# The first norm of three stages made one stage earlier, one residual carried over, and a two-row bf16 matmul widened to 128 rows

### What does this kernel compute?

```python
x = x + _layernorm(_L0_attn_ref(_layernorm(x), ...))   # 32 query heads, 8 key heads of 64
x = x + _layernorm(_L0_ffn_ref(_layernorm(x), ...))    # 8 experts of 176, the best 2 weighted, and a shared part of 352
x = x + _layernorm(_L1_attn_ref(_layernorm(x), ...))   # latent attention, 16 heads, latent width 64, rope width 64
x = x + _layernorm(_L1_ffn_ref(_layernorm(x), ...))    # gated, 1024 wide
# the attention of layer 1:
scores = jnp.einsum('bqhd,bkhd->bhqk', q, k) * scale   # causal
attn = softmax(jnp.where(mask, scores, min), axis=-1)
out = jnp.einsum('bhqk,bkhd->bqhd', attn, v).reshape(B, S, N_HEADS * V_DIM) @ Wo
# _layernorm: (x - mean) / sqrt(var + 1e-5)
```

### What was edited?

Four things are changed. (1) The attention stages make the norm of sequence 0 for the feed forward behind them, and f0 makes it for a1, in their final section (`next_center`, `next_norm`), on the same tiles `x[0]`, into a buffer that both stages share; the stages behind leave out their own. (2) In the prologue of a feed forward the transposes come ahead of the first weights. (3) f0 leaves its last output transposed but not normed in `yT` (`y_kept`), and a1 norms and adds it during its first sequence (`f_center`, `f_residual`). (4) In a1 `minus_one` and `mrow` are used over all 128 rows: rows from 2 on of `minus_one` are zero.

```diff
@@ feed_forward_steps
         if tiles[0] == 0:
-            opening("center")
+            opening("xT")
             add("weights", 0)
-            opening("norm")
-            opening("xT")
             add("c_recip")
@@
             beside(t, 4)
+            if moe and tiles[-1] == nt - 1 and t in (8, 9):
+                add("next_center" if t == 8 else "next_norm")
             if t >= 1:
                 add("high", t - 1)
@@
             down(nt - 1)
-            leaving("yT")
-            leaving("y_center")
-            leaving("residual")
+            if moe:
+                for c in range(2):
+                    add("y_kept", c, ring=True)
+            else:
+                leaving("yT")
+                leaving("y_center")
+                leaving("residual")
@@ feed_forward
-        xn = m.sb("xn", [P, TT, D])
+        xn = const["xn"]
@@
+            dve.sem_inc(xn_ready, 1)
@@
+                    if kind == "next_center":
+                        norm.statistics(nc, dve, x_of(0), NSEQ)
+                    if kind == "next_norm":
+                        norm.rstd_ready(dve, NSEQ)
+                        for j, tile in enumerate(x_of(0)):
+                            norm.apply(nc, xn[:, j, :], tile, j)
@@
-                    if kind == "c_yT":
+                    if kind in ("c_yT", "y_kept"):
                         c, = args
@@ SLOTS: (False, 3) and (True, 1)
+        "next": [11, 12.5],
@@ attention_steps, beside
         elif has_next:
             place("early", early())
+        else:
+            place("next", [lambda: add("next_center"), lambda: add("next_norm")])
+        if latent and p == 1 and not has_prev:
+            place("y_rest", [lambda: add("f_center"), lambda: add("f_residual")])
@@ attention
-        rot = m.sb("rot", [P, TT, RW])
-        xnt = at(rot, 0, (D, TT), (1, D))
+        rot = m.sb("rot", [P, TT, RW]) if latent else w["rot"]
+        xnt = w["xn"][:] if latent else at(rot, 0, (D, TT), (1, D))
@@
                         if latent:
-                            nc.gpsimd.memset(w["minus_one"][0:MROWS], -1.0)
-                            nc.gpsimd.memset(w["mask_row"][:, 0:3 * P], 0.0).then_inc(set_up, 1)
+                            nc.gpsimd.memset(w["minus_one"][:], 0.0).then_inc(q_moved, 1)
+                            nc.gpsimd.memset(w["mask_row"][:, 0:3 * P], 0.0)
+                            nc.gpsimd.memset(mrow[:], 0.0)
+                            pool.wait_ge(q_moved, 1)
+                            nc.gpsimd.memset(w["minus_one"][0:MROWS], -1.0).then_inc(set_up, 1)
@@
-                    if kind == "center":
+                    if kind == "center" and not (latent and steps is prologue):
@@
+                    if kind == "next_center":
+                        norm.statistics(nc, dve, tiles_of(0), NSEQ)
+                    if kind == "next_norm":
+                        norm.rstd_ready(dve, NSEQ)
+                        for j, tile in enumerate(tiles_of(0)):
+                            norm.apply(nc, xnt[:, j, :], tile, j)
+                    if kind == "f_center":
+                        norm_y.statistics(nc, dve, [addend[:, j, :] for j in range(TT)], -1)
-                    if kind == "norm":
+                    if kind == "norm" and not (latent and steps is prologue):
@@
-                    if kind == "residual":
-                        done = b - args[0]
+                    if kind in ("residual", "f_residual"):
+                        done = b - args[0] if kind == "residual" else -1
@@
                             terms = [(keyh[:, kv, kt], qs[0]), (keyl[:, kv, kt], qs[0]), (keyh[:, kv, kt], qs[1]),
-                                     (w["minus_one"][0:MROWS], shift[0:MROWS])]
+                                     (w["minus_one"][:], shift)]
```

More of the change, by code:

```diff
@@ L526, in section @@
                         norm.power(nc, pool, n)
+                    if kind == "next_center":
+                        norm.power(nc, pool, NSEQ)
                     if kind == "y_center":
@@ L686, in section @@
                                                 ALU.add).then_inc(misc_free, 1)
-                    if kind == "c_yT":
+                    if kind in ("c_yT", "y_kept"):
                         c, = args
                         if c == 1:
-                            banks = [last_item(steps, s + 1, "c_yT", c) for c in range(2)]
+                            banks = [last_item(steps, s + 1, kind, c) for c in range(2)]
                             for c in range(2):
@@ L828, in section @@
                         ins.then_inc(dn_done, 1)
-                    if kind == "yT":
+                    if kind in ("yT", "y_kept"):
                         c, = args
@@ L1375, in section @@
                         norm.power(nc, pool, nx)
+                    if kind == "next_center":
+                        norm.power(nc, pool, NSEQ)
+                    if kind == "f_center":
+                        norm_y.power(nc, pool, -1)
                     if kind == "topT" and not latent:
@@ L1497, in _ @@
             dve.sem_inc(misc_free, 4)
+            if latent:
+                dve.sem_inc(xn_ready, 1)
             dve.sem_inc(scaled, RSLOTS)
@@ L1697, in section @@
                         ins.then_inc(y_normed, 1)
-                        dve.wait_ge(y_normed, 2 * done + 1)
-                        for j, tile in enumerate(tiles_of(done)):
+                        dve.wait_ge(y_normed, 2 * done + (3 if latent else 1))
+                        for j, tile in enumerate(tiles_of(done if kind == "residual" else NSEQ - 1)):
                             ins = nc.vector.tensor_tensor(tile, tile, addend[:, j, :], ALU.add)
                         ins.then_inc(y_normed, 1)
-                        dve.wait_ge(y_normed, 2 * done + 2)
+                        dve.wait_ge(y_normed, 2 * done + (4 if latent else 2))
                         nc.vector.memset(pause[:, 1:2], 0.0)
@@ L2103, in build_program @@
         m0 = Names(nc, layer0, "layer0")
-        const0 = dict(const, mask_row=m0.sb("mask_row", [P, 4 * P], BF16), kcos=m0.sb("kcos", [P, TT, 32]), ksin=m0.sb("ksin", [P, TT, 64]))
+        rot = m0.sb("rot", [P, TT, HPAIR * HD0])
+        const0 = dict(const, rot=rot, mask_row=m0.sb("mask_row", [P, 4 * P], BF16), kcos=m0.sb("kcos", [P, TT, 32]), ksin=m0.sb("ksin", [P, TT, 64]))
         attention0(nc, a, x, const0, carried, 0)
         layer0.close()
+        const["xn"] = m.sb("xn", [P, TT, D])
         lent = lent_memory(nc, ctx, a, carried)
```

### Where does the old version spend its time?

One profiled execution on the slowest core, in us unless ns is written; L12 is line 12 of the kernel. 1 busy time (PEld: TensorE's weight loads), 2 busy tenths in 40 slices (PEclk: granted clock), 3 DMA queues, 4 the chain that ended last, 5 costly groups with the idle time before them and its releaser, 6 DMA issues. The chain is left out here.

```text
span 2061.3 us, 28331 instructions
## 1 busy us (share of the span) xinstructions
PE 1873.2 (91%) x8031; PEld 1332.1 (65%) x8031; DVE 1303.4 (63%) x3086; ACT 1111.2 (54%) x2102; POOL 905.4 (44%) x755
## 2 busy tenths in 40 slices
PE   5889989989899989986899997899999999997997
PEld 3666666666666666664677786666666666664776
DVE  5666666767667666763686755656556556644665
ACT  3686667777677667765333322265465455554231
POOL 3576646676577657764000000255345345442000
PEclk9899999999999999998999997899999999998999
DMA  2011101111111011012300021000000000002000
GB/s 98 22 33 38 33 28 52 43 33 32 45 43 43 28 41 40 33 32 74 98 9 1 0 82 46 1 2 22 7 18 22 12 12 21 23 11 78 16 21 20
DMA packets 37755, 67.41 MB, mean 33 GB/s; under 512 B 13808, under 2 KB 16496, under 8 KB 37104
## 3 DMA queue, kind: packets, MB, share of 16 engines
q1 hardware_dynamic: 37616, 65.77, 10.1%
HBM read 62.46 MB, written 2.88 MB: 32 GB/s over the span
## 5 line engine op out<-in xcount | busy, mean ns | idle before, releaser
L1403 POOL TENSOR_TENSOR a_probs_l<-a_probs,a_probs_h 128x512 fp32r<-128x512 f32 x320 | 429.9, 1350 | 272.6 <-ACT a_probs L1474 164.6
L1403 POOL TENSOR_TENSOR lent_high<-a_probs,lent_high 128x512 fp32r<-128x512 f32 x160 | 207.4, 1296 | 276.6 <-ACT a_probs L1474 157.2
L1474 ACT ACTIVATE a_probs<-a_score 128x512 f32<-128x512 f32 x480 | 286.2, 596 | 16.1 <-POOL lent_high L1403 12.5
L1472 ACT ACTIVATE a_probs_h<-a_score 128x512 fp32r<-128x512 f32 x320 | 191.9, 600 | 188.9 <-PE a_score L1841 185.0
L561 ACT ACTIVATE f_sg<-f_gate 128x512 f32<-128x512 f32 x88 | 52.6, 598 | 272.0 <-PE f_gate L742 271.8
L1398 POOL TENSOR_TENSOR a_rot<-a_rot,a_crossed 128x512 f32<-128x512 f32 (+2 forms) x160 | 156.1, 979 | 92.2 <-DVE a_crossed L1591 91.7
L1472 ACT ACTIVATE lent_high<-a_score 128x512 fp32r<-128x512 f32 x160 | 95.7, 598 | 178.6 <-PE a_score L1841 177.0
L1635 DVE CUSTOM_DVE_ANT_0 a_misc<-a_misc,layer_mask_row 128x384 f32<-128x384 f32 (+1 forms) x256 | 154.4, 645 | 27.3 <-PE a_misc L1810 21.7
L1841 PE MATMUL a_score<-a_qa,a_keyh 128*128 128x512 f32 x320 | 137.2, 429 | 34.3 <-ACT a_probs L1474 29.9
L1810 PE MATMUL a_misc<-a_keyh,a_qa 128*128 128x512 f32 (+3 forms) x512 | 159.9, 393 | 7.9 <-DVE a_mcol L1635 7.8
L1483 ACT ACTIVATE a_drow<-a_pv 1x512 f32<-1x512 f32 x192 | 113.0, 589 | 99.7 <-PE a_pv L1854 96.0
(11 more groups left out here) (247 smaller groups left out, 4646.2 us busy)
## 6 DMA issues: line engine op xcount, KB each, us to landing
a_rtile<-a_recips SPq DMA_DIRECT2D x120, 128.0 KB, 2.8
f_stage<-in_f_weights SPq DMA_DIRECT2D x22, 384.0 KB, 3.4
a_wq_raw<-in_a_query SPq DMA_DIRECT2D x16, 512.0 KB, 3.6
t_wo<-in_a_out SPq DMA_DIRECT2D x16, 512.0 KB, 3.5
t_wo<-a_recips SPq DMA_DIRECT2D x56, 128.0 KB, 2.8
a_rowsums<-a_drow SPq DMA_DIRECT2D x192, 2.0 KB
t_out<-a_recips SPq DMA_DIRECT2D x4, 512.0 KB, 6.0
t_out<-in_a_wo SPq DMA_DIRECT2D x1, 2048.0 KB, 8.4
```

The lines of the kernel that those rows point to most:

```text
L1403: nc.gpsimd.tensor_tensor(probs_l[:, i % 2, :], probs[:, i % WHOLE, :], probs_h[:, i % 3, :].bitcast(F32), ALU.subtract).then_inc(lows_rea ...
L1472: nc.scalar.activation(probs_h[:, i % 3, :], score[i % 2][:], ACT.Exp, scale=scale)
L1474: nc.scalar.activation(probs[:, i % WHOLE, :], score[i % 2][:], ACT.Exp, scale=scale).then_inc(probs_ready, 1)
```

### How long did it take before?

| what | before |
|---|---|
| time, median of 3 runs (lowest, highest) | 2072.84 us (2062.93, 2075.6) |
| profiled execution: its own time, its span | 2063.07 us, 2061.3 us |
| mean granted TensorE clock | 0.965 |
| TensorE matmuls busy, weight loads busy | 1873.2 us (91%), 1332.1 us (65%) |
| VectorE, ScalarE, GpSimd busy | 1303.4 us (63%), 1111.2 us (54%), 905.4 us (44%) |
| second exponential of a unit, `a_probs` on ScalarE, mean | 596 ns |
| subtraction of a unit in a1, `lent_high` on GpSimd, mean | 1296 ns |
| units of a1, first and last matmul with `minus_one` | 160, at 1328.5 us and 1875.8 us |
| window 1560 to 1870 us (a1): TensorE busy, granted clock | 297.85 us of 310, 0.99 |

### What was predicted before the run?

TensorE was taken to bound the kernel where the change acts, waiting for others at three stages' fronts. The widened matmul's 30 us and the fronts' 16 made 2073 - 46, about 2027 us, in 2009 to 2049.

### Faster or slower?

Change in run time: -1.7%.

| what | before | after |
|---|---|---|
| time, median of 4 runs each (lowest, highest) | 2068.42 us (2062.93, 2075.6) | 2032.87 us (2031.53, 2040.33) |
| ratio to before, 95% interval | | 0.9833 (0.9807 to 0.9859) |
| profiled execution: its own time, its span | 2063.07 us, 2061.3 us | 2040.33 us, 2038.5 us |
| TensorE matmuls busy | 1873.2 us | 1851.9 us |
| VectorE, ScalarE, GpSimd busy | 1303.4, 1111.2, 905.4 us | 1318.4, 1112.7, 906.6 us |

The change took 35.5 us off the median, 1.7%. The profiled execution after is the slowest of its four and that before is close to the fastest of its own, so the two spans lie only 22.8 us apart.

The account below looks back on a forecast made before the run.

Parts of the forecast that it names:

- What a two-row matmul costs: Layer 1's attention units: the two-row maxima matmul costs about 0.29 us, 0.19 on diagonal units; 28 + 12 = 40 us.
- How much of the 40 us reaches the end: Layer 1's attention: 30 us of the widened matmul's 40 were taken as the gain in time.
- such units can't shrink: Layer 1's attention: 1.91 us units without side work stay, as second exponential (0.60) and GpSimd subtraction (1.30) form a loop.
- The fronts: Starts of three stages: about 5 us off each feed forward, 8 to 9 off the second attention; 18, 16 taken.
- That the VectorE work of the moved norms lies in slack: Stage ends, where the norms are now made: the moved VectorE work costs no time; no size given.
- The strongest way to the other side: ScalarE-GpSimd loop holds every unit, late weights hold feed forwards: only 10 us won, 2063 us; within 1% had chance 0.07.

### Why the time fell to 2033 and not to 2027

The change won 35.5 us (2068.4 to 2032.9, ratio 0.9833, 0.9807 to 0.9859); 46 were forecast, with 2009 to 2049 us as the range. The time misses by 6 us and the gain by 10, as the forecast started from 2073 us, the median of three runs of the kernel before, and four give 2068; that the time misses by less is luck. The main cause is the widened matmul: on the kernel before, with nothing else changed, it took 20.3 us off, and the 160 units of layer 1's attention (each 4 heads x 128 queries x 128 keys) shrank from 547.4 to 525.7 us. The earlier norms, the transposes ahead of the weights and the carried residual give about as much: the changed kernel with two rows put back took 2044.8 us, 0.9% under the kernel before.

- What a two-row matmul costs was priced from the distances of matmul starts, at 0.29 us in a plain unit and 0.19 in a diagonal one, which has the causal mask's matmul too, 40 us over 160 units. That held: the four matmuls that took 1.21 us take 0.92. With 64 rows in place of 128 the matmul starts 0.32 us after the one in front, as with two, and the units take 545.4 us, so the cost doesn't grow as the rows get fewer than 64; a 65-row fp32 matmul in layer 0's attention starts 0.24 us after the one in front and the next one 0.23 us behind it, so it has none. The Trainium skill says in TensorEngine Tiling (Array Packing), Key Properties, that a change of the array's tiling mode drains TensorE; the trace fits that, with 0.1 us ahead of a matmul of 2 or 64 rows and 0.09 to 0.2 behind it. No run shows whether it is such a drain or only the next weight load, which starts 0.31 us after a two-row matmul's start and 0.01 us after that of one with 128 rows.
- How much of the 40 us reaches the end is the step that was mis-sized: 30 were taken and 19 to 22 came by the traces (18.6 before against after, 20.1 and 21.7 with that one edit alone; the times of these two edits differ by 11.9 and 20.3 us). The ten were taken off because ScalarE's second exponential (0.60 us) and GpSimd's subtraction (1.30 us) share a buffer, so that units of 1.91 us without side work (projections, transposes and output placed between) couldn't shrink. The subtraction does hold the units back: with half of it left out, the 128-row kernel's units are 31.5 us shorter than the two-row kernel's instead of 20.1, and the shortest distance of two second exponentials, 1.97 us before and after the change, is 1.44. But that such units can't shrink was wrong for single ones: of the 13 that lasted under 1.95 us on TensorE, seven went from 1.91 to 1.61 us, and only the six near the stage's end took longer, 2.05 us or more. Most of what is missing lies in units with side work: the 71 that had lasted 2.45 to 4 us gave 4 us (7 with the 128 rows alone), where the distances promise 17. TensorE's idle time in the units rose by 10.8 us, behind GpSimd's subtraction and also behind VectorE, which scales the output and splits the queries.
- The fronts, the waits of TensorE at the start of the three later stages, were put at 16 us net. They shrank as said: about 5 us in each feed forward, where the router's split or the first weights are waited for instead, and 8.2 us up to the first unit of layer 1's attention, 18 in all by the traces. With two rows put back the fronts alone gave 18 us (10 to 26).
- That the VectorE work of the moved norms lies in slack was wrong at the end of layer 0's attention. Beside GpSimd the norm's scaling took 4.25 us instead of 1.37 and held up the last scaling of the output behind it, and the output projection started 2.4 us after the matmul in front. With the norms placed behind that scaling the projection followed after 0.23 us and the kernel took 2026.2 us; since its ratio, 0.9817 (0.9779 to 0.9855), overlaps that of the change, the stall is shown and its price isn't settled. The Trainium skill says in GPSIMD Engine Reference, Specifications, that GpSimd shares its SBUF interfaces with VectorE, with contention for VectorE instructions in a two-port mode or with two inputs in SBUF; the trace agrees that VectorE is slowed, with 4.25 us for that work beside the subtractions, and no run shows which mode the scaling runs in.
- The strongest way to the other side, 2063 us with every unit held at its pace by ScalarE and GpSimd, didn't come: the units with 128 rows were 19 to 22 us shorter in all.

### What carries over to other kernels?

Read a matmul's cost from the distance to its neighbours' starts, not from its own duration: the two-row matmul showed 384 ns, less than the 390 of the wide one, and cost 0.2 to 0.3 us more in a unit. A contraction of 64 rows or fewer between full ones is worth padding with zeros to the full array, as 160 such paddings gave 20 us here. Before an instruction is moved into another engine's slack, look at what stands behind it in that engine's order and at what else runs beside it, and count a gain of one engine only up to the pace of the next, in every unit and not only in the shortest: of 40 us on TensorE about half came through here.

### What did the hardware show that was not expected?

- 64 rows cost as much as two (545.4 us and 548.9 us for the units, 528.8 with 128), while a matmul of 65 rows, in fp32, had no such cost (0.24 us to the one in front, 0.23 to the one behind).
- A gap of about 2 us on TensorE didn't always have the same price. In the changed kernel the granted clock was 0.50 in the 6.2 us behind the gap at the end of layer 0's attention, and the eight matmuls took 6.73 us; with two rows put back, behind a gap of 2.05 us in the same place, it was 1.00:

```profile
950.40:953.60 3.20, 3.19 (x9) 1.52 (x9) 0.00 (x0) 0.00 (x0) 0.00 (x0) 1.00 0.00 0
```

- The front of layer 1's attention was granted unequal clocks in kernels that have the same code there: 0.52 in the first 20 us of its block in the changed kernel and 0.76 in the one with two rows put back.
